# Gate and up products of a gated network: two matmuls a bank on whole values for six on high and low parts

## The edit

Weights of gate and up, and the turned tokens, are each kept as one F32 tensor. The two low parts of the weights and those of the tokens are no longer computed, TensorE waits for ScalarE's copy where it waited for VectorE's subtraction, and a bank is built by two matmuls on F32 operands.

```diff
@@ combine_l0, VectorE
                 if n:
                     add_outputs(n - 1)
-                dve.wait_ge(wq_ready, n + 1)
-                if n < 2:
-
-                    high, low = (w[:].rearrange("p a n -> p (a n)") for w in (wgT, wuT)[n])
-                    dve.wait_ge(wT_read, 3 * n + 3)
-                    for g in range(3):
-                        part = slice(g * 512, (g + 1) * 512)
-                        chain.add(v.tensor_tensor(low[:, part], psum[:, 3 * n + g], high[:, part].bitcast(F32), ALU.subtract))
@@ combine_l0, ScalarE
-            for n, dst in enumerate((wgT[0], wuT[0], wdT)):
+            for n, dst in enumerate((wgT, wuT, wdT)):
@@ ffn_l1
-        hqT_hi, hqT_lo = sb("hqT_hi", [P, KC, T], F32R), sb("hqT_lo", [P, KC, T], F32R)
+        hqT = sb("hqT", [P, KC, T])
@@ ffn_l1, TensorE
-            passes = [(k, i, j) for k in range(KC) for i, j in ((0, 0), (0, 1), (1, 0))]
-
             def turn(b):
                 pe.wait_ge(s["hq_ready"], b + 1)
                 if b:
-                    pe.wait_ge(s["hT_lo"], b * KC)
+                    pe.wait_ge(s["hT_read"], b * KC)
...
             def product(n, b):
                 if n == 0:
-                    pe.wait_ge(s["hT_lo"], (b + 1) * KC)
-                w, hqT = (wgT, wuT)[n], (hqT_hi, hqT_lo)
+                    pe.wait_ge(s["hT_read"], (b + 1) * KC)
+                w = (wgT, wuT)[n]
...
-                    for k, i, j in passes:
-                        last = nc.tensor.matmul(psum[:, at % GU_BANKS], w[i][:, k, m * P:(m + 1) * P], hqT[j][:, k, b * S:(b + 1) * S],
-                                                start=(k, i, j) == passes[0], stop=(k, i, j) == passes[-1])
+                    for k in range(KC):
+                        last = nc.tensor.matmul(psum[:, at % GU_BANKS], w[:, k, m * P:(m + 1) * P], hqT[:, k, b * S:(b + 1) * S],
+                                                start=k == 0, stop=k == KC - 1)
@@ ffn_l1, ScalarE
-            def high(b):
+            def keep_turned(b):
                 for k in range(KC):
                     act.wait_ge(s["hT_psum"], b * KC + k + 1)
-                    nc.scalar.activation(hqT_hi[:, k, b * S:(b + 1) * S], psum[:, T_BANK + k], ACT.Copy).then_inc(s["hT_hi"], 1)
+                    nc.scalar.activation(hqT[:, k, b * S:(b + 1) * S], psum[:, T_BANK + k], ACT.Copy).then_inc(s["hT_read"], 1)
@@ ffn_l1, VectorE
-            def low(b):
-                for k in range(KC):
-                    dve.wait_ge(s["hT_hi"], b * KC + k + 1)
-                    v.tensor_tensor(hqT_lo[:, k, b * S:(b + 1) * S], psum[:, T_BANK + k], hqT_hi[:, k, b * S:(b + 1) * S].bitcast(F32),
-                                    ALU.subtract).then_inc(s["hT_lo"], 1)
...
-            low(0)
-            low(1)
             kept_max(0, gate, 0)
-            low(2)
             kept_max(0, gate, 1)
-            low(3)
             kept_max(0, gate, 2)
@@ build
-            wgT, wuT = ([sb(f"{n}_{part}", [P, KC, FF], F32R) for part in ("hi", "lo")] for n in ("wgT", "wuT"))
+            wgT, wuT = (sb(n, [P, KC, FF]) for n in ("wgT", "wuT"))
```

More of the change, by code:

```diff
@@ L1468, in ffn_l1 @@
         S_G, I_G, S_U, I_U, C2, S_2, I_2, SO_IN, S_O, I_O, T0, T1 = (k12[:, i:i + 1] for i in range(12))
-        names = ("link", "ln_done", "mx_ready", "gmax_ready", "h16_ready", "hq_ready", "hT_psum", "hT_hi", "hT_lo", "gu_psum", "gu_read",
+        names = ("link", "ln_done", "mx_ready", "gmax_ready", "h16_ready", "hq_ready", "hT_psum", "hT_read", "gu_psum", "gu_read",
                  "gate_scale", "a", "sig", "b", "gated", "round2", "u", "a2_first", "a2", "o_product", "final", "o", "y_psum", "y_read")
@@ L1551, in _ @@
             rounded(1)
-            high(0)
+            keep_turned(0)
             rounded(2)
-            high(1)
+            keep_turned(1)
             rounded(3)
             keep(0, 0)
-            high(2)
+            keep_turned(2)
             keep(0, 1)
-            high(3)
+            keep_turned(3)
             keep(0, 2)
```

## The computation

```python
def _L1_ffn_ref(x, w_gate, w_up, w_down):
    x = act_qdq(x)                                   # scale from the largest |x| of all tokens
    up = act_qdq(x @ lpbq_dequant(w_up).T)           # w: 768 x 256, rounded in blocks of 32
    gate = act_qdq(x @ lpbq_dequant(w_gate).T)
    sig = fixed_qdq_u16(jax.nn.sigmoid(gate))
    gate = act_qdq(gate * sig)
    o = act_qdq(gate * up)
    return o @ lpbq_dequant(w_down).T
...
x = x + _L1_ffn_ref(_layernorm(x, axis=-1), L1_ffn_w_gate, L1_ffn_w_up, L1_ffn_w_down)
```

## The kernel as it stood

| | |
|---|---|
| time, median of 3 runs | 1646.75 us (1644.12 to 1646.91) |
| the profiled execution's own time | 1655.94 us |
| its span in the profile | 1654.2 us |
| TensorE matmuls busy | 1253.3 us, 76% |
| VectorE busy | 813.3 us, 49% |
| ScalarE busy | 589.6 us, 36% |
| GpSimd busy | 334.5 us, 20% |

### Profiler output for the unedited kernel

The page is one execution under the profiler, slowest core; times in us unless marked ns, Lnnn a source line. Parts: engine busy times, 40 slices in busy tenths (PEclk is TensorE's granted clock), DMA queues, the critical chain, the costliest instruction groups (busy, mean ns, idle before and its releaser), DMA issues. The chain is left out here.

```text
span 1654.2 us, 21553 instructions
## 1 busy us (share of the span) xinstructions
PE 1253.3 (76%) x7490; PEld 925.9 (56%) x7490; DVE 813.3 (49%) x1561; ACT 589.6 (36%) x1269; POOL 334.5 (20%) x345
## 2 busy tenths in 40 slices
PE   3599898997059999993148888889888888849227
PEld 1233343436059999993136676667666666648126
DVE  6478666644201011012756644663565366465971
ACT  1044344451023333331224434443454345236550
POOL 4121110000520000002823331331233133200000
PEclk9689896776579999997569999999999999969659
DMA  6432222216345555544301101110111111000001
GB/s 195 129 85 76 78 84 76 74 49 204 146 159 183 172 188 189 173 153 171 99 26 39 40 26 27 39 52 1 46 37 34 27 39 31 9 0 1 0 0 51
DMA packets 63457, 132.64 MB, mean 80 GB/s; under 512 B 10912, under 2 KB 31520, under 8 KB 63232
## 3 DMA queue, kind: packets, MB, share of 16 engines
q1 hardware_dynamic: 52304, 103.75, 20.4%
q0 software_dynamic: 9136, 23.61, 4.6%
q10 hardware_dynamic: 1920, 3.93, 0.7%
HBM read 88.52 MB, written 25.95 MB: 69 GB/s over the span
## 5 line engine op out<-in xcount | busy, mean ns | idle before, releaser
L1212 POOL TENSOR_TENSOR pr<-pr,inv 128x512 f32<-128x512 f32 (+1 forms) x128 | 159.1, 1253 | 391.0 <-DVE inv L1406 391.0
L1343 ACT ACTIVATE pr<-psum,nmax 128x256 f32<-128x256 f32 (+1 forms) x256 | 132.8, 526 | 220.3 <-DVE nmax L1401 220.3
L638 DVE TENSOR_REDUCE nmax<-psum 128x1 f32<-128x512 f32 x256 | 159.6, 678 | 52.4 <-PE psum L474 52.3
L575 ACT ACTIVATE probs<-psum 128x1024 f32<-128x1024 f32 x128 | 124.8, 1022 | 159.9 <-PE psum L485 159.6
L990 ACT ACTIVATE hidT<-psum,b1T 128x128 f32<-128x128 f32 x312 | 89.1, 368 | 184.3 <-PE psum L954 184.2
L1257 PE MATMUL psum<-k_hilo,q_hilo 128*128 128x256 f32 (+1 forms) x256 | 103.9, 406 | 63.7 <-DVE k_hilo L1393 56.9
L954 PE MATMUL psum<-xT,w 128*128 128x128 f32 x1248 | 147.2, 277 | 0.0
L954 PEld LDWEIGHTS psum<-xT,w 128*128 128x128 f32 x1248 | 143.9, 193 | 0.4 <-DVE xT L1000 0.3
L474 PE MATMUL psum<-ks,qs 50*128 50x512 f32 x256 | 115.0, 590 | 38.1 <-DMA ks<-k_scr 28.4
L965 PE MATMUL psum<-w_all,hidT 128*128 x624 | 141.0, 379 | 0.0
L1007 DVE TENSOR_TENSOR y<-psum,b 128x256 f32<-128x256 f32 x39 | 16.5, 424 | 250.0 <-PE psum L965 250.0
(11 more groups left out here) (277 smaller groups left out, 2214.7 us busy)
## 6 DMA issues: line engine op xcount, KB each, us to landing
w<-in_w SPq DMA_DIRECT2D x39, 1024.0 KB, 5.0
q_lohi<-q_hilo SPq DMA_DIRECT2D x64, 256.0 KB, 3.6
w_all<-in_w SPq DMA_DIRECT2D x8, 1024.0 KB, 12.3
xs_scr<-zeros POOLq DMA_DIRECT2D x8, 624.0 KB, 6.9
xs<-xs_scr SPq DMA_DIRECT2D x39, 128.0 KB, 4.9
ys_scr<-y POOLq DMA_DIRECT2D x39, 128.0 KB, 2.0
ks<-k_scr SPq DMA_DIRECT2D x32, 144.0 KB
qs<-q_scr SPq DMA_DIRECT2D x32, 136.0 KB
```

Of the source, the lines that this page charges most:

```text
L575: nc.scalar.activation(probs[:, c % 2, 2 * p:2 * p + 2], psum[:, S2_FIRST + 2 * p:S2_FIRST + 2 * p + 2], ACT.Exp).then_inc(probs_ready, 1)
L638: v.tensor_reduce(nmax[:, i % NBUF, at:at + 1], got("max", i, s), AX.X, ALU.max, negate=True).then_inc(item_read, 1)
L1212: nc.gpsimd.tensor_tensor(pr[:, qt, :, 0:w], pr[:, qt, :, 0:w], inv[:, qt].unsqueeze(2).to_broadcast([P, 2, w]), ALU.mult).then_inc(s["p_r ...
L1343: last = nc.scalar.activation(pr[:, qt, a, 0:w], psum[:, 2 * (u % 2) + a, 0:w], ACT.Exp, bias=nmax[:, qt, a:a + 1], accum_out=sums[:, qt, ...
```

## Forecast, written ahead of the run

The prediction took the gated network's chain of waits, TensorE's products, then ScalarE's sigmoid into VectorE, as the bound. 10.7 us for slower banks less 0.8 us for a dropped subtraction gave +9.9 us: 1656.5 us, range 1653 to 1660.

## On the chip

Slower: a run takes 0.58% more time than it did.

| | before | after |
|---|---|---|
| time, median of 16 runs each | 1646.83 us (1644.12 to 1655.42) | 1656.82 us (1652.19 to 1664.11) |
| ratio, after to before | | 1.0058, 95% interval 1.0043 to 1.0072 |
| the profiled execution's own time | 1655.94 us | 1655.01 us |
| its span | 1654.2 us | 1653.1 us |
| TensorE matmul records | 7490 | 7394 |

The changed kernel is 10.0 us slower, and 1656.5 us was forecast. The two profiled spans say the opposite, because the profiled execution of before, at 1655.94 us, was slower than each of the 16 timed ones; so the stages have to be compared, each from its own first instruction.

The account below looks back on a forecast made before the run.

Parts of the forecast that it names:

- Each whole-value matmul is two records of 0.43 us: Gated network, TensorE: two whole-value matmuls make a bank 4 x 0.43 = 1.72 us, 0.36 more than before.
- Thirty of the 48 banks count: Gated network: the chain holds five products of six banks before the first sigmoid, 30 x 0.36 = +10.7 us.
- the rate: TensorE ahead of the first sigmoid: 30 banks, each 0.36 us longer on whole values, +10.7 us.
- the subtraction ahead of the second turn: Gated network: VectorE's subtraction, 0.70 us and two hand-overs on the chain, goes away, -0.8 us.
- Nothing from the weight stage: Weight stage: six VectorE subtractions and waits, some 7 us, lie before a 6.82 us wait for the gathers: 0.
- VectorE does not absorb the shift: Gated network: VectorE's first gated product waited 5.2 us for ScalarE, so the shift reaches it whole.
- The time in hand at the next chunk: VectorE's next gated product had 3.3 us in hand; up products 2.1 us longer leave it so.
- The way to the other side: TensorE, 30 banks: one 0.43 us record a matmul, 0.86 us a bank, 15 us less; faster by over 0.2%: 0.03.

## Review

### Why the prediction was right

The main cause of the outcome: a matmul of 512 columns on whole F32 values keeps TensorE for two records of 0.43 us, 0.86 us, where one on rounded values (the format F32R) takes one record of 0.227 us. Two of the first kind make a bank in 1.72 us, six of the second in 1.36 us. Thirty such banks stand on the chain of waits between the turned tokens and the first sigmoid, and the kernel went from 1646.83 to 1656.82 us.

- **Each whole-value matmul is two records of 0.43 us.** This was read from other lines of the kernel before, and it held: 96 records for 48 matmuls in each of the gate and up products, 24 in 10.30 us, 0.429 us each. The Trainium skill, "FP8 and Floating Point Precision", section "TensorE Precision Notes", says that true FP32 takes four passes through the array; the trace agrees, with 0.858 us against 0.227 us for one matmul on rounded values, a factor of 3.8. By that rule two matmuls stand for eight passes and replace six. The kernel before with eight matmuls a bank on parts took 1660.56 us where before took 1645.08 us, and its stage from the first turn of tokens to the first down product was 13.5 us longer; its bank took 1.82 us, against 1.72 us for two whole-value matmuls.
- **Thirty of the 48 banks count.** Eight matmuls a bank on parts cost 0.45 us more a bank; 30 banks make 13.6 us of that and 48 make 21.8 us, and 13.5 us were measured. In the changed kernel, with half of the matmuls left out of up's second to fourth chunk, 15.4 us less streaming, the stage from the first turn to the first down product took 144.69 us against 145.03 us. With half left out of up's first chunk, 5.15 us less, it took 139.81 us. A later up product takes TensorE 10.3 us and VectorE's work on a chunk takes 11.7 us (1521.71 to 1533.42 us), so TensorE stays ahead there.
- **The terms.** Forecast +10.7 us for the rate: 10.66 us measured. Forecast -0.8 us for the subtraction ahead of the second turn: -0.72 us. Missing in the sum was the clock: TensorE's first product ran 2.7 us at the half clock, 1.0 us before, and lost 1.43 us instead of 0.58 us. Some 0.36 us of that follow from the change itself, by an estimate: the product begins 0.72 us sooner, and that time is spent at half speed, so the shorter wait is worth only half. The rest is the clock, which rose 1.0 us later behind the first turn.
- **Part of the closeness is luck.** The forecast sum was +9.9 us, the stage in the profile +10.77 us, the times +10.0 us, with an interval from 7.1 to 11.9 us. The times cannot show a term of 0.85 us, and that they came so near to the sum says nothing about it.
- **Nothing from the weight stage.** VectorE lost six subtractions and their waits, some 7 us, and waited 18.8 instead of 11.3 us for the gathers. From its first weight reduction to the next stage's first matmul it took 72.72 us before, 72.82 us after, and 72.65 us in the changed kernel with the subtractions put back.
- **VectorE does not absorb the shift.** Its first gated product still waited 5.21 us for ScalarE, and its chain took 40.15 us in both. The time in hand at the next chunk was said to stay 3.3 us and was 2.9 us (ScalarE's copy ended at 1530.56, VectorE went on at 1533.42 us): a small slip that costs nothing.
- **The way to the other side, that TensorE takes a whole-value matmul in one record** (1631 us), did not come about, since the records come in pairs here too. How much depends on the format is shown by the changed kernel with weights and tokens rounded to F32R, the low parts left out: 1619.89 us against 1645.92 us for before, with the same two matmuls a bank.

One thing would have misled whoever compared only the two profiles: the profiled span after is 1.1 us shorter than the span before. The code up to the weight stage is the same in the two kernels, but reached its first weight reduction at 773.11 us before and at 762.42 us after, and between 758.7 and 769.4 us in the five experiments. What moves it stays open.

### What to carry to other kernels

Count what a matmul on whole values streams, not how many matmuls there are: at 512 columns it took 0.858 us here, almost four times the 0.227 us of one on rounded values. So three products of high and low parts were cheaper than one whole product (0.68 us), and four were 6% dearer (0.91 us). What such a saving or loss is worth is set by the banks ahead of the first consumer that waits; here 18 of 48 ran beside a busier VectorE. Where a printed chain joins two instructions in one line, look in the timeline which of them the next one waited for. And compare a stage from its own first instruction: before and after were 10.7 us apart ahead of the weight stage, where their code is the same.

### What the runs showed of the hardware that was not expected

How soon TensorE's clock rises differs between executions of the same code. After an idle stretch at a granted clock of 0.50 it went to 1.00 at 7.4 us behind the first turn in the changed kernel's profile, and at 6.1 us (1461.1 us, first turn at 1454.95) in the one with the weights' subtractions put back, whose gated network is the same. The first gate product took 11.73 and 11.07 us accordingly, where the steady time is 10.30 us.

Over the four profiles with that first product on two whole-value matmuls a bank (the changed kernel, the subtractions put back, and half of the matmuls left out of up's later chunks or of its first) it took 11.07, 11.38, 11.66 and 11.73 us, 0.77 to 1.43 us above the steady time. In the two profiles in which the product still waits for VectorE's subtraction, the excess was smaller: 0.58 us in the kernel before (clock up at 6.4 us) and 0.46 us with eight matmuls a bank (11.35 against 10.89 us, clock up at 6.1 us). So 0.66 us of spread are there without any change up to the end of this product, and the 0.85 us between before and after are more than that. Half of the 0.72 us of earlier start is one part; whether the removed wait also delays the clock was not tried, and one profile a kernel cannot tell.
